# A graph network on one core: TensorE reads its table numbers as four bytes to a word

## The diff under test

The table of buckets is written as bytes, and the windows get a second table of bytes with eight places for each six supertiles. TensorE loads 32-bit words, four in place of 16 and two in place of six, and forms each number as a shift and a mask of the word. VectorE writes the second table in the preparation. The single window that `look_back` loads still comes from the old table.

```diff
-        tile_bucket = sb("tile_bucket", [1, 3, TA3], I32)
+        tile_bucket = sb("tile_bucket", [1, 3, TA3], U8)
         super_win = sb("super_win", [1, NS], I32)
+        super_bytes = sb("super_bytes", [1, -(-NS // RB), 8], U8)
...
-        bucket_of = tile_bucket[0:1, :, :].rearrange("p q t -> p (q t)")
+        bucket_words = tile_bucket[0:1, :, :].rearrange("p q t -> p (q t)").bitcast(I32)
+        window_words = super_bytes[0:1, :, :].rearrange("p q t -> p (q t)").bitcast(I32)
...
+            def bytes_of(table, at, size, limit, why):
+
+                _, w = nc.values_load_multi_w_load_instructions(
+                    table[0:1, ds(at, size)], engines=[ET.PE], min_val=0, max_val=(1 << 31) - 1,
+                    skip_runtime_bounds_check_because=why)
+                return [((x >> (8 * k)) & 255).with_bounds(min_val=0, max_val=limit) for x in w for k in range(4)]
...
                     if b == 0:
 
-                        many = BLK if isinstance(g, int) and g == AG - 1 else 4 * BLK
-                        buckets[:] = values(bucket_of, g * BLK, many, NW * R - 1, BUCKET)
+                        many = AG % 4 if isinstance(g, int) and g == AG - 1 else 4
+                        buckets[:] = bytes_of(bucket_words, g, many, NW * R - 1, BUCKET)
...
                     if b == 0:
-                        many = min(RB, NS - s) if isinstance(s, int) else RB
-                        windows[:] = values(super_win, s, many, NW - 1, CLAMPED)
+                        windows[:] = bytes_of(window_words, 2 * n, 2, NW - 1, CLAMPED)
...
                     then(v.tensor_scalar(super_win[0:1, :], ps[0:1, 4, 0:NS], -1.0, None, ALU.add))
+                    then(v.memset(super_bytes[:, :, :], 0))
+                    for q0, rb in ((NS // RB * RB, RB), (NS, NS % RB)):
+                        q = q0 // RB if rb == RB else NS // RB
+                        at0 = 0 if rb == RB else NS // RB * RB
+                        rows0 = slice(0, q) if rb == RB else slice(q, q + 1)
+                        then(v.tensor_scalar(super_bytes[0:1, rows0, 0:rb],
+                                             ps[0:1, 4, at0:q0].rearrange("p (q t) -> p q t", t=rb), -1.0, None,
+                                             ALU.add))
```

## The computation

```python
def rgcn_conv(x, src, dst, etype, W, root, bias):
    n, r = (x.shape[0], W.shape[0])
    msg = x[src]
    seg = dst * r + etype
    sums = jax.ops.segment_sum(msg, seg, num_segments=n * r)
    cnt = jax.ops.segment_sum(jnp.ones((src.shape[0],), dtype=x.dtype), seg, num_segments=n * r)
    h = (sums / jnp.maximum(cnt, 1.0)[:, None]).reshape(n, r, -1)
    return jnp.einsum('nrf,rfo->no', h, W) + x @ root + bias

u = jax.nn.relu(rgcn_conv(x, src, dst, edge_type, W1, root1, b1))
u = jax.nn.relu(rgcn_conv(u, src, dst, edge_type, W2, root2, b2))
return rgcn_conv(u, src, dst, edge_type, W3, root3, b3)
```

## Where the time went without the edit

| what | value |
|---|---|
| median of three runs | 4687.87 us |
| profiled execution: its own time, its span | 4695.39 us, 4693.6 us |
| TensorE matmuls busy | 3614.0 us (77%) |
| VectorE busy | 3208.5 us (68%) |
| GpSimd busy | 2402.4 us (51%) |
| ScalarE busy | 1801.6 us (38%) |
| chain of work that ended last | PE 31%, POOL 23%, issue 22%, DVE 19% |
| mean granted TensorE clock | 0.892 of full speed |

### One profiled run, no edit

One profiled execution on the slowest core, in us unless ns is written; L12 is line 12 of the kernel. 1 busy time (PEld: TensorE's weight loads), 2 busy tenths in 40 slices (PEclk: granted clock), 3 DMA queues, 4 the chain that ended last, 5 costly groups with the idle time before them and its releaser, 6 DMA issues.

```text
span 4693.6 us, 107364 instructions
## 1 busy us (share of the span) xinstructions
PE 3614.0 (77%) x27568; PEld 2900.4 (62%) x27569; DVE 3208.5 (68%) x8264; ACT 1801.6 (38%) x4389; POOL 2402.4 (51%) x2369
## 2 busy tenths in 40 slices
PE   3589888988976666666668778788778778777876
PEld 1546655656645555555545777775777776777775
DVE  8958777777877777777765665665665665665666
ACT  0015554544521111111113334664333665333665
POOL 2877777777227777777740002772001774000775
PEclk9559888988987778787878999999999999999999
DMA  1111111111023222222331776773776764677676
GB/s 44 37 47 52 48 51 47 47 49 45 8 59 79 75 77 78 76 77 76 79 43 59 214 214 196 203 205 102 214 213 201 203 203 123 191 215 211 194 204 173
DMA packets 675286, 555.19 MB, mean 118 GB/s; under 512 B 160663, under 2 KB 586837, under 8 KB 675230
## 3 DMA queue, kind: packets, MB, share of 16 engines
q0 software_dynamic: 111712, 277.47, 20.8%
q1 hardware_dynamic: 563518, 277.07, 20.6%
HBM read 309.23 MB, written 245.08 MB: 118 GB/s over the span
## 4 chain that ended last, share of the span: by engine, by line
PE 31%; POOL 23%; issue 22%; DVE 19%; DVEq 3%; DMA 1%; ACT 1%; POOLq 0%; ACTq 0%; SPq 0%
PE ps L831 16%; POOL slot_rows L640 12%; PE ps L834 12%; POOL y_sb L651 11%; DVE mid L1631 5%; DVE mid L1647 5%; DVE a_code L1627 2%; DVE iota_h L1627 2%; DVEq L1647 1%; DMA y_sb<-in_x_dram,idx_st 1%; DVE mid L1560 1%; DVEq L402 1%; DVE y_sb L1292 1%; DVE y_sb L1262 0%; PE ps L922 0%
## 5 line engine op out<-in xcount | busy, mean ns | idle before, releaser
L663 POOL DMA_INDIRECT mid<-msgs,block_idx x750 | 724.1, 965 | 1521.9 <-DMA msgs<-mid 1265.1
L831 PE MATMUL ps<-mid 128*128 128x128 f32 (+3 forms) x7668 | 1153.0, 295 | 192.2 <-DVE mid L1647 187.5
L675 ACT ACTIVATE mid<-ps 100x50 f32<-100x50 f32 (+3 forms) x1869 | 760.7, 420 | 1107.2 <-PE ps L834 646.6
L831 PEld LDWEIGHTS ps<-mid 128*128 128x128 f32 (+3 forms) x7668 | 830.7, 175 | 366.3 <-issue 320.3
L651 POOL DMA_INDIRECT y_sb<-in_x_dram,idx_st x808 | 791.9, 980 | 419.3 <-issue 249.6
L640 POOL DMA_INDIRECT slot_rows<-y_sb,row_st x784 | 868.1, 1107 | 264.5 <-issue 237.2
L834 PE MATMUL ps<-y_sb,mid 128*128 x6552 | 786.8, 278 | 229.6 <-DVE mid L1631 222.8
L834 PEld LDWEIGHTS ps<-y_sb,mid 128*128 128x128 f32 x6552 | 748.6, 192 | 269.6 <-issue 269.5
L1647 DVE TENSOR_SCALAR mid<-iota,slot_lo,slot_w 128x128 f32<-128x128 f32 x2250 | 654.4, 365 | 347.2 <-PE ps L831 325.2
L834 PE MATMUL ps<-y_sb 128*128 128x193 f32 x1616 | 441.2, 429 | 267.0 <-DVE mid L1560 186.7
L834 PEld LDWEIGHTS ps<-mid 100*128 100x128 f32 (+2 forms) x1884 | 354.7, 210 | 387.3 <-ACT mid L675 211.3
(11 more groups left out here) (250 smaller groups left out, 3469.4 us busy)
## 6 DMA issues: line engine op xcount, KB each, us to landing
msgs<-mid SPq DMA_DIRECT2D x819, 256.0 KB, 2.6
y_sb<-slot_rows SPq DMA_DIRECT2D x101, 268.0 KB, 3.0
y_sb<-in_edge_attr_dram SPq DMA_DIRECT2D x54, 256.0 KB
y_sb<-in_x_dram,idx_st POOLq DMA_INDIRECT x808, 2.5
slot_rows<-y_sb,row_st POOLq DMA_INDIRECT x784
mid<-msgs,block_idx POOLq DMA_INDIRECT x750, 3.7
y_sb<-in_edge_attr_dram SPq DMA_DIRECT2D x44, 224.0 KB
mid<-codes SPq DMA_DIRECT2D x204, 8.0 KB
```

What stands on the lines that cost most here:

```text
L663: nc.gpsimd.indirect_dma_start(out=rows[:, s % RB, :], out_offset=None, in_=msg_blocks, in_offset=bass.IndirectOffsetOnAxis(ap=block_idx[: ...
L675: return nc.scalar.activation(o, i, func, **kw)
L831: return nc.tensor.matmul(o, a, b, start=False, stop=False, skip_group_check=True)
```

## Measured

The kernel now needs 6.4% more time.

The kernel became slower: 4988.29 us median (4985.89 to 4992.08) against 4688.43 us before in the same comparison; the ratio is 1.0639, with a 95% interval of 1.0621 to 1.0658. The profiled execution's span grew from 4693.6 to 4984.1 us, by 290.5 us.

A forecast was written before the change was run, and what follows sets the result against it. The prediction took TensorE's own queue as the bound, with its sequencer's loads making the gaps between batches. Savings of 115 and 24 us, less 31 us for unpacking, gave net about -108 us: 4570 us, range 4480 to 4670 us.

The forecast's parts named there:

- The gap of 1.1 us in the message phase: Message phase, between batches of four groups: TensorE's sequencer loading 16 numbers makes the 1.09 to 1.15 us gap, not VectorE.
- Shift and mask are spread among the matmuls: Both phases: unpacking hides under matmuls except at the first product after each load, about 0.1 us, 330 times: 31 us back.
- One load is worth 47 ns: Message phase: each number loaded costs 47 ns, so 12 fewer save 0.56 us a batch, 204 batches: 115 us.
- The gather phase gains 24 us: Gather phase: 2 loads in place of 6 save 0.19 us, 42 times a layer: 24 us.
- The strongest way to slower: Message phase: unpacking cannot hide, 1.5 us a batch against 0.56 us saved, about 4880 us; slower at all had chance 0.17.
- The milder form: Message phase: half of the unpacking operations hidden, ending near 4720 us; no chance of its own, slower at all 0.17.

## Afterwards

### Why the prediction was wrong

The prediction was 4570 us, with a range of 4480 to 4670 us and a chance of 0.77 for faster; measured were 4988.29 us. The main cause is that TensorE's sequencer, the part that runs register instructions and hands matmuls on, sets the pace of the message phase, before and after the change, and not the matmuls. One turn of the loop there, a period, is one load of bucket numbers and the products of four groups. The sequencer's typical steps add up to 4.86 us of a period of 4.95 us before and to 6.39 of 6.43 us after. The change took 1.21 us from the load and put 28 register operations of 0.097 us, 2.72 us, in its place, 204 times; that is 308 us, and the message phases became 305 us longer. Loading 16 words as before and only adding the unpacking gave 5264.43 us, and leaving the unpacking out of the four-word load gave 4535.03 us, both against 4694.18 us before.

- *The gap of 1.1 us in the message phase is TensorE's sequencer and not VectorE.* Right. With four words loaded and no unpacking, the gap fell to 0.4 us while VectorE did the same work.
- *Shift and mask are spread among the matmuls and issued ahead while the array works; only those of the first product show, 31 us in all.* This step failed, and it decided the outcome: it put the operations' time under the matmuls without looking at whether the sequencer had time to spare. They are spread among the matmuls, as said, but a sequencer that is busy all through the period has no free time in which to run them. Its lead over the array within a batch (in one period before, it reached the load 0.84 us before the last record's end) was not spare: it was spent on the load that followed, and ran out there. The 28 operations cost 2.72 us a period, 554 us over the kernel, in place of about 0.1 us a load.
- *One load is worth 47 ns, so 12 fewer save 0.56 us a batch, 115 us.* Wrong in kind and in size. The time of a load was taken to grow by 47 ns with each number. A batch's numbers are fetched by one load instruction in both kernels (583 load instructions on TensorE's queue in each trace). That instruction's step went from 1.604 to 0.391 us: 1.21 us saved, twice the forecast, about 247 us. The price was taken from the visible gaps, and a gap shows only the part of the load that the lead did not cover.
- *The gather phase gains 24 us.* Right in direction, too large: with the windows alone loaded as packed words, the three gather phases gained 9 us in the profiles, and the kernel took 0.9975 of its time (0.9964 to 0.9987). The longest gaps, at the loads, went, but one or two register operations of 0.097 us now stand between the end of TensorE's wait for a mask and the first product, and gave part of it back.
- *The strongest way to slower: the unpacking cannot hide, 32 operations at 47 ns against 0.56 us saved, 4880 us.* This was the right mechanism, with two sizes off by half: an operation takes 97 ns, there are 28, and the load gives back 1.21 us. 28 x 0.097 - 1.21 = 1.51 us, times 204 is 308 us, which is what happened. Slower at all had been given a chance of 0.17. The milder form, with half of the operations hidden, was not seen: with four packed words and a single mask for each number, 16 operations in place of 28, none of them hid. They cost 16 x 0.093 = 1.49 us a period, the shorter load gave back 0.97 us, and the kernel was slower than before (ratio 1.0199, 1.0182 to 1.0216).

What could have been read beforehand: the prediction had rightly found the sequencer behind the gap of 1.1 us, but took it to be free during the 3.83 us of matmuls. The trace of before holds the records of TensorE's queue, and there they step one after another through the whole period, 4.86 of 4.95 us. An argument that instructions hide under matmuls needs the sequencer's own time per product, not only the array's.

### What to carry to other kernels

Count the sequencer's instructions for one turn of a loop as work with a price, as one counts matmuls: here about 0.1 us for each register operation and 0.12 us for each product with a computed address. When their sum is the period, packing data to shorten a load pays only if unpacking costs fewer operations than the load's saving divided by that price (1.21 / 0.097, about 12 for 16 numbers here). A dense row of matmuls is no proof that their queue has time to spare: after the change they were busy for 87.6 of 100 us in the message phase, and the queue still set the pace.

### What the runs showed of the hardware

- One load instruction fetched up to 16 registers here, and its time was no plain multiple of their number. One window in the preparation took about 0.30 us; two words of windows 0.54 us; four words 0.33 us after the change, but 0.56 us with one mask for each number and 0.69 us without unpacking; six words 0.82 or 1.48 us in turns; sixteen words 1.55 us. Neither the alternation nor the difference between the four-word loads was taken apart; their cause stays open. The Trainium skill, Runtime: NRT & Kernel Launch, section Instruction fetch mechanics, puts a bulk load of registers at about 200 ns each, for loads from the chip's memory; here sixteen words took 1.55 us, under 100 ns each, from the on-chip table.
- The branch back was recorded at 0.208 us on TensorE's queue, and the next instruction started 0.266 us after it. In the trace of before, 396 of TensorE's 407 branches took 0.207 us or more and the other 11 took 0.076 us, while most of VectorE's took 0.056 us and most of ScalarE's and SyncE's 0.045 us. The Trainium skill, Advanced Engine Details and Errata, section Control Flow Timing, gives about 108 ns for a compare-and-branch; no engine here stands at that figure.
- With 16 words loaded and unpacked, the mean granted clock of TensorE was 0.88 of full speed in the stretch from 2600 to 2700 us, in the message phase (1.00 in that stretch of all the other kernels): it stood at the lower level, 1.2 GHz, for 3.41 us at a time and at 2.4 GHz between. Between the batches from 2660 to 2690 us TensorE stood without matmuls for 1.4 to 3.1 us. Over the first layer's message phase the register operations stepped 0.097 us in the median at either level (774 of them at the lower, 1526 at the higher), so the sequencer's steps did not follow the array's clock.
